# A four-layer graph network on one core: table splits moved into the spline passes, layer norms by row groups inside the products, output stored by groups

## The chip, the cores and the metric

The kernel runs on one core of a Trainium2 chip. The time is device time of one execution in microseconds; before the change the median of three runs is 13837.99 us (13837.48 to 13842.67). The engines are PE (matrix products), DVE (vector), ACT (scalar), POOL (GpSimd, which here issues the gathers), and SP, which issues plain DMAs.

## The reference

6250 nodes with 64 features, 200000 edges sorted by destination. Four layers, each followed by a residual and a layer norm over the 64 features:

```python
x = layernorm(x + spline(x))      # two spline convolutions: h0 = x@w[0], h1 = x@w[1],
                                  # mean over incoming edges of (1-u)*h0[src] + u*h1[src], + x@root + bias
x = layernorm(x + attention(x))   # sigmoid attention; sum, mean and max over both edge ends; concat @ weight
x = layernorm(x + gcn(x))         # three graph convolutions with relu; concat with x @ lw
x = layernorm(x + softmax_att(x)) # softmax attention over incoming edges; + x
# layernorm(x) = (x - mean) / sqrt(var + 1e-5), per node
```

## The kernel before, in words

Nodes lie as 128 partitions x 49 rows (J = 49, tile `xs`, [128, 49, 64] f32), edges as 128 partitions x 1568 steps. Program text is split in blocks (`nc.Block()`): inside a block each engine runs its own list in the order in which it was written, and all engines meet at its end. `Chain` makes every DVE step wait for the one before it.

**Spline pass** (`spline_pass`, called with k = 0 and k = 1). 98 rounds of 16 edges per partition. In a round POOL issues 14 row gathers (L548) into one of two `msg` buffers; the other two rows are looked up on PE from the node table, held as three bf16 parts (`x_parts`) that sum to the f32 value. ACT weighs the rows (L583), then DVE chains 16 running sums (L761) and builds the one-hot masks of the next round. ACT hands POOL the indices of a round (L566, `stage_index`) once the round two back is chained and ranked. Ahead of the rounds DVE runs a setup of its own (L707 to L720) and PE a first look-up of 42 products.

**Ahead of the first pass** a block of its own makes keys (L2183 to L2187, `turn_keys`), splits the table `xs` into `x_parts` (`split_wide`, L819 and L821: cast, subtract, cast, subtract, cast), and makes the carry masks (L359 to L366). Ahead of the second pass the same split of `h` stands in the fetch block, after the product that makes `h`.

**Fetch block** (`complete_and_fetch`). POOL gathers the finished sums by 49 gathers (L279), seven to a group; beside it `dense` computes products.

**`dense`** works through seven groups of seven rows. ACT copies the group's rows (L173), PE turns them (L210), DVE copies them out of PSUM (L128), PE multiplies (L222, L226), DVE adds the bias (L136). PE's list is turn(i+1), multiply(i), turn(i+2), multiply(i+1) and so on. With `prepare`, DVE first prepares the group's rows (L2211 for the spline's mean, L2528 to L2532 for the softmax) and ACT's copy waits for that; DVE's list is prepare(i), copy_out(i), add_bias(i-1). Without it ACT's list holds the copies up to two groups ahead of the product.

**Layer norm** (`layer_norm`) is a block of its own after each layer's last `dense`: eight DVE steps over all 49 rows (L430 to L440) with one square root on ACT (L447) in their midst. At the end `finish` stores `xs` to `out` with three DMAs (L1964).

Of the kernel before, what the change touches and what calls it, by code (L numbers as in the profile page):

```python
# [26 lines left out]
C = 64  # L27
# [48 lines left out]
def flat(ap):  # L76
    return ap.rearrange("p a b -> p (a b)")
# [5 lines left out]

def dense(nc, sig, xs, weights, out, width, store=None, bias=None, block=None, scope=None, prepare=None, ready=0, pack=None):

# [6 lines left out]
    with ExitStack() as ctx:  # L92
# [17 lines left out]
        dve_s = sig["dve_step"]  # L110
        dve_base, prepared = dve_s.base, [0]
        copied, turned, turned_sb, product, saved, moved = (sig[n] for n in ("copied", "turned", "turned_sb", "product", "saved", "moved"))
# [8 lines left out]
        @block.vector  # L121
        def _(dve):
            def copy_out(i, b):
                dve.wait_ge(turned.sem, turned.base + i + 1)

                dve.wait_ge(product.sem, product.base + i - 1)
                for k in range(K):
                    ins = nc.vector.tensor_copy(flat(xt[k][b][:]), flat(tp[k][0:pack[k] * k_dims[k], 0:len(starts[k]), :]))  # L128
                ins.then_inc(turned_sb.sem, 1)

            def add_bias(i, b):
                if bias is None:
# [5 lines left out]
            if prepare:  # L138
                step = Chain(dve, dve_s.sem, dve_base)
                for i in range(GROUPS):  # L140
                    prepare(dve, step, i, slice(i * G, (i + 1) * G))
                    prepared[0] = (step.n - dve_base) // (i + 1)
                    copy_out(i, i % 2)
                    if i:
                        add_bias(i - 1, (i - 1) % 2)
                add_bias(GROUPS - 1, 0)
                if bias is not None:
                    dve.wait_ge(saved.sem, saved.base + GROUPS)
                dve_s.base = step.n
                return  # L150
            copy_out(0, 0)
            with dve.Fori(0, GROUPS // 2) as j:
                for b in range(2):
                    copy_out(2 * j + b + 1, 1 - b)
                    add_bias(2 * j + b, b)
            add_bias(GROUPS - 1, 0)
            if bias is not None:

                dve.wait_ge(saved.sem, saved.base + GROUPS)

        @block.scalar
        def _(act):
            if ready:
                act.wait_ge(dve_s.sem, ready)

            def copy(i, b):

                act.wait_ge(turned.sem, turned.base + i - 1)
                if prepare:

                    act.wait_ge(dve_s.sem, dve_base + prepared[0] * (i + 1))
                for k in range(K):
                    ins = nc.scalar.activation(xin[k][b][:], xs[k][:, bass.ds(i * G, G), :], ACT.Copy)  # L173
                ins.then_inc(copied.sem, 1)

            def save(i, b):
# [3 lines left out]
                nc.scalar.activation(out[:, bass.ds(i * G, G), 0:width], acc[b % ACCS][:, 0:G, 0:width], ACT.Copy).then_inc(saved.sem, 1)  # L180

            if prepare:
                copy(0, 0)
# [147 lines left out]

def carry_masks(nc, sig, first, last, link, step_pen, use_pen, block=None, scope=None, ready=None):

# [3 lines left out]
    with ExitStack() as ctx:  # L337
# [3 lines left out]
        near = ctx.enter_context(nc.sbuf_tensor(f"near{uid}", [P, 2 * P], F32))  # L341
        ps = ctx.enter_context(nc.psum_tensor(f"pmask{uid}", [P, 512], F32))
        block = block or ctx.enter_context(nc.Block())
# [107 lines left out]

def spline_pass(nc, sig, table, width, edge, parts, running, final, zeros, cleared=()):

# [13 lines left out]
    with ExitStack() as ctx:  # L467
# [45 lines left out]
        INIT = 2 * per  # L513
        Q = RANKED // GROUP

        @block.sync
# [35 lines left out]
        def _(act):  # L552
# [31 lines left out]

            stage_index(0, 0)
            stage(0, 0)
# [237 lines left out]

def turn_keys(nc, sig, block, scope, key, keys):

# [3 lines left out]
    turned = scope.enter_context(nc.sbuf_tensor(f"turned_keys{uid}", [P, KEY_BLOCKS, P], F16))  # L830
    ps = scope.enter_context(nc.psum_tensor(f"p_keys{uid}", [P, 8, P], F32))
    pe_s, act_s, dve_s, moved = (sig[n] for n in ("pe_step", "act_step", "dve_step", "moved"))
# [1137 lines left out]
def gnn(nc, out, x, src, dst, u, ew, labels, label_rows, attrs, spline1, root1, bias01, spline2, root2, bias02,  # L1970
# [3 lines left out]
    with ExitStack() as ctx:  # L1974
# [200 lines left out]
        with ExitStack() as tmp:  # L2175
            h = sb("h0", [P, J, C], F32, tmp)
            with ExitStack() as made:
                wide_key, in_class = (sb(n, [P, T], F32, made) for n in ("wide_key", "in_class"))
                rest = sb("x_rest", [P, J, C], F32, made)

                def wide_keys(step):

                    step(V.tensor_scalar(in_class[:], src_hi[:, 0:T], -float(WIDE_CLASS // 2), 1.0 / WIDE_CLASS, ALU.add, ALU.mult))  # L2183
                    step(V.tensor_scalar(in_class[:], in_class[:], ROUND, None, ALU.add))
                    step(V.tensor_scalar(in_class[:], in_class[:], -ROUND, None, ALU.add))
                    step(V.scalar_tensor_tensor(wide_slot[:, 0:T], in_class[:], -float(WIDE_CLASS), src_hi[:, 0:T], ALU.mult, ALU.add))
                    step(V.scalar_tensor_tensor(wide_key[:], in_class[:], float(P), src_lo[:, 0:T], ALU.mult, ALU.add))  # L2187

                with nc.Block() as block:
                    on_vector(nc, sig, wide_keys, block)  # L2190
                    turn_keys(nc, sig, block, made, wide_key, wide_key_rows)
                    on_vector(nc, sig, lambda step: split_wide(nc, xs[:], rest, x_parts, step), block)
                    carry_masks(nc, sig, first_dst_f[:], last_dst_f[:], link, step_pen, use_pen, block, made)
            for k in range(2):
# [3 lines left out]
                if k == 0:  # L2198
                    edge |= {"extra": ew_s, "dst_lo": dst_lo, "dst_hi": dst_hi, "count": cnt_dst}
                spline_pass(nc, sig, x_rows if k == 0 else h_rows, width, edge, x_parts, running[width], final, zeros,  # L2200
                            cleared=() if k == 0 else (steps(begun_x), steps(begun_s)))
                with ExitStack() as fetch:
                    if k == 0:
                        node_ranges(nc, sig, cnt_dst, begin_dst, end_dst, first_at)
                    agg_k, own = sb(f"agg0_{k}", [P, J, width], F32, fetch), sb(f"own{k}", [P, J, C], F32, fetch)
                    rest = sb("h_rest", [P, J, C], F32, fetch) if k == 0 else None

                    def mean(dve, step, g, cut):
# [8 lines left out]
                    def beside(block, scope):  # L2217

                        dense(nc, sig, [node_rows], [w_root[k][:]], own, C, bias=b0[0][:] if k == 0 else y, block=block, scope=scope)
                        if k == 0:  # L2220

                            on_vector(nc, sig, inverse_degree, block)
                            dense(nc, sig, [agg_k[:, :, 0:2 * C]], [w_knots[0][:]], h, C, nodes(h_rows), bias=own, block=block, scope=scope, prepare=mean)
                            on_vector(nc, sig, lambda step: split_wide(nc, h[:], rest, x_parts, step), block)

                            def keep_and_residual(step):
# [5 lines left out]
                        else:  # L2232

                            node_ranges(nc, sig, cnt_src, begin_src, end_src, None, block, scope)
                            moves(nc, sig, later_weights, block)
                            dense(nc, sig, [agg_k], [w_knots[1][:]], y, C, bias=own, block=block, scope=scope, prepare=mean)
# [4 lines left out]
        src_key = rank  # L2241

        def finish():
# [7 lines left out]
        with ExitStack() as tmp:  # L2251
# [133 lines left out]
            with ExitStack() as rows:  # L2385
# [23 lines left out]
                combine(agg_src, 0, LABELS, 0, r_src, comb_src)  # L2409
            dense(nc, sig, [comb_src, comb_lab], [w_src[:], flat(w_lab[:])], y, C, bias=y, pack=(1, GROUP_SLOTS))  # L2410
            layer_norm(nc, sig, y, xs)
        if stop == 1:
# [3 lines left out]
        with ExitStack() as tmp:  # L2416
# [47 lines left out]
            on_vector(nc, sig, lambda step: relu(step, x4))  # L2464
            dense(nc, sig, [x4], [flat(lws1_two[:])], y, C, bias=y, pack=(2,))
            layer_norm(nc, sig, y, xs)
        if stop == 2:
# [3 lines left out]
        with ExitStack() as tmp:  # L2471
# [62 lines left out]
            def after(block, scope):  # L2534

                on_vector(nc, sig, lambda step: step(V.tensor_tensor(twice[:], xs[:], xs[:], ALU.add)), block)
                dense(nc, sig, [attr_sum], [wes[:]], y, C, bias=y, block=block, scope=scope, prepare=normalised)
# [3 lines left out]
            layer_norm(nc, sig, y, xs)  # L2541

        finish()

# [48 lines left out]
```

## Time and profile before

| | us |
|---|---|
| profiled execution, its own time | 13855.51 |
| span of its trace | 13853.5 |
| median of the three timed runs | 13837.99 |
| busy: PE, DVE, POOL, ACT | 10100.9, 10122.8, 9526.1, 4380.8 |
| share of the span: PE, DVE, POOL, ACT | 73%, 73%, 69%, 32% |
| first spline pass, first to last gather issued | 71.2 to 1830.2 |
| second spline pass, first to last gather issued | 1979.9 to 3733.7 |
| layer norms, start of the first step | 3846.2, 8535.5, 12063.9, 13827.0 |

A row of the timeline has the start in us, the busy time in us, the engine, the line of the program, the operation, what it writes and reads, how many instructions are merged, and in brackets the idle time of the engine before it with what ended that idle time. No engine is busy in all of the span, so the change has to be read where its steps stand.

### The profile page before, as it was taken

The numbers are of one execution on the slowest core, as the hardware profiler recorded it, in microseconds if no ns is written. First come the engines' busy times: TensorE is split into PE (matmuls) and PEld (weight loads), VectorE is DVE, ScalarE is ACT, GpSimd is POOL, SyncE is SP. The second block draws the span as 40 slices with busy tenths as digits, with TensorE's granted clock in tenths as the row PEclk, the third lists the DMA queues.
The fourth block names the chain that finished last, engine by engine and source line by source line (L and its number), as shares of the span: only waits on it lengthen the run. The fifth ranks groups of instructions, "written<-read, shape, count | busy, mean of one in ns | idle before, by whom it ended". The sixth has DMA issues, their size and how long they took to land. (4 is left out here: it accounts for less than half of the span.)

```text
span 13853.5 us, 232972 instructions
## 1 busy us (share of the span) xinstructions
PE 10100.9 (73%) x69204; PEld 6182.5 (45%) x69204; DVE 10122.8 (73%) x24127; ACT 4380.8 (32%) x14847; POOL 9526.1 (69%) x9691
## 2 busy tenths in 40 slices
PE   6777767777755555555654555996996999879996
PEld 3444444444422222222221114996996555534443
DVE  8888866666666666666666996775775777678887
ACT  3444434444423333333333331111111111123332
POOL 6777757777767777777777003776776777577776
PEclk9888878888867777777776666998998999789998
DMA  2333323333323333333333773221221222123332
GB/s 87 87 90 87 87 72 120 116 117 120 106 68 90 95 92 90 97 90 92 95 90 107 280 273 99 48 48 38 48 48 37 50 49 49 34 69 85 87 86 67
DMA packets 648150, 1243.57 MB, mean 90 GB/s; under 512 B 211522, under 2 KB 395879, under 8 KB 597507
## 3 DMA queue, kind: packets, MB, share of 16 engines
q1 hardware_dynamic: 322624, 900.74, 18.8%
q0 software_dynamic: 311136, 280.43, 11.4%
q10 hardware_dynamic: 14337, 61.82, 1.2%
q8 instruction: 18, 0.29, 0.0%
q14 instruction: 35, 0.28, 0.0%
HBM read 475.76 MB, written 768.08 MB: 90 GB/s over the span
## 5 line engine op out<-in xcount | busy, mean ns | idle before, releaser
L997 PE MATMUL p_slots<-part,one_lo 128*128 128x208 bf16 (+1 forms) x27048 | 3058.9, 276 | 226.9 <-DVE one_lo L1015 225.4
L957 POOL DMA_INDIRECT rows<-gcn_table,index x2450 | 2420.7, 988 | 893.6 <-issue 730.4
L997 PEld LDWEIGHTS p_slots<-part,one_lo 128*128 128x128 bf16 x27048 | 2467.5, 98 | 818.2 <-DVE one_lo L1015 265.3
L1306 PE MATMUL a_p_slots<-att_part,a_one_lo 128*128 128x455 bf16 x8232 | 1753.1, 378 | 294.5 <-DVE a_one_lo L1329 294.4
L614 PE MATMUL p_slots<-x_part,key_lo 128*128 128x448 bf16 x8316 | 1870.4, 387 | 67.9 <-DVE key_lo L720 46.2
L1238 POOL DMA_INDIRECT sent<-a_out_rows,a_place x1568 | 1581.8, 1009 | 483.2 <-issue 477.0
L548 POOL DMA_INDIRECT msg<-x_rows,index x1372 | 1313.5, 957 | 511.3 <-issue 438.5
L548 POOL DMA_INDIRECT msg<-h_rows,index x1372 | 1315.7, 959 | 498.3 <-issue 428.7
L761 DVE SCALAR_TENSOR_TENSOR run<-run,keep,msg 128x129 f32<-128x129 f32 (+1 forms) x3136 | 1112.9, 355 | 620.6 <-ACT msg L583 516.0
L1733 PE MATMUL e_p_slots<-soft_part,e_one_lo 128*128 128x455 bf16 x7203 | 1428.2, 358 | 109.2 <-DVE e_one_lo L1756 109.2
L1229 POOL DMA_INDIRECT a_rows<-att_table,a_index x1176 | 1201.9, 1022 | 365.4 <-issue 328.9
L1690 POOL DMA_INDIRECT e_rows<-soft_table,e_index x1225 | 1163.2, 950 | 393.8 <-issue 348.7
L1306 PEld LDWEIGHTS a_p_slots<-att_part,a_one_lo 128*128 128x128 bf16 x8232 | 835.3, 102 | 1313.5 <-DVE a_one_lo L1329 438.0
L614 PEld LDWEIGHTS p_slots<-x_part,key_lo 128*128 128x128 bf16 x8316 | 860.2, 106 | 930.7 <-issue 279.4
L1322 PE MATMUL a_p_label<-w_labels,a_label 128*128 128x512 f32 x392 | 359.1, 1070 | 1227.9 <-DMA a_label_row<-in_label_rows 1227.9
L1733 PEld LDWEIGHTS e_p_slots<-soft_part,e_one_lo 128*128 128x128 bf16 x7203 | 701.6, 98 | 802.2 <-DVE e_one_lo L1756 130.7
L1404 DVE TENSOR_TENSOR y<-y,a_rows 128x1024 f32<-128x1024 f32 x98 | 121.3, 1238 | 1177.9 <-DMA a_rows<-att_table,a_index 1177.7
L1045 DVE TENSOR_TENSOR picked<-p_slots,one_hi 128x832 f32<-128x832 f32 (+1 forms) x588 | 706.3, 1201 | 315.9 <-PE p_slots L997 309.8
L583 ACT ACTIVATE msg<-msg,weight 128x64 f32<-128x64 f32 x3136 | 779.2, 338 | 198.1 <-DMA msg<-h_rows,index 190.7
L1322 PEld LDWEIGHTS a_p_label<-w_labels,a_label 128*128 128x128 f32 x392 | 113.8, 320 | 1369.8 <-issue 1369.5
L1048 DVE TENSOR_REDUCE rows<-picked 128x64 f32<-128x832 f32 (+1 forms) x588 | 702.4, 1195 | 10.2
L1256 ACT COPY a_index<-src_i 128x12 int32 (+1 forms) x100 | 20.1, 201 | 2131.2 <-DMA a_rows<-att_table,a_index 2057.1
(468 smaller groups left out, 17362.5 us busy)
## 6 DMA issues: line engine op xcount, KB each, us to landing
running_dst<-a_run SPq DMA_DIRECT2D x98, 1600.0 KB
running_src<-s_run SPq DMA_DIRECT2D x98, 1600.0 KB
running<-run SPq DMA_DIRECT2D x98, 1032.0 KB
running<-run SPq DMA_DIRECT2D x98, 1024.0 KB
running<-e_run_rows SPq DMA_DIRECT2D x98, 656.0 KB
s_rows<-sent ACTq DMA_DIRECT2D x98, 584.0 KB, 7.0
begun_x<-zeros SPq DMA_DIRECT2D x98, 512.0 KB
a_xdst<-begun_x SPq DMA_DIRECT2D x98, 512.0 KB
```

The lines of the kernel that those rows point to most:

```text
L548: pool.indirect_dma_start(out=msg[h][:, K + k, 0:C], out_offset=None, in_=table, in_offset=offsets(index[h][:, k:k + 1])).then_inc(gathere ...
L583: nc.scalar.activation(msg[h][:, k, C:2 * C], msg[h][:, k, 0:C], ACT.Copy, scale=weight[h][:, k:k + 1]).then_inc(weighed, 1)
L614: ins = nc.tensor.matmul(p_slots[:, k, 0:C * WIDE_CLASS], key_lo[h][:, c, e:e + P], flat(part[:, c, :, :]), start=c == 0 and part_no == 0, ...
L761: step(nc.vector.scalar_tensor_tensor(run[h][:, k, :], before, keep[h][:, k:k + 1], msg[h][:, k, :], ALU.mult, ALU.add))
L957: pool.indirect_dma_start(out=rows[h][:, KS[h] + k, :], out_offset=None, in_=table, in_offset=offsets(index[h][:, k:k + 1])).then_inc(gath ...
L997: ins = nc.tensor.matmul(to, one_lo[h][:, q, e:e + P], flat(part[:, q, :, :]), start=q == 0 and part_no == 0, stop=q == CLASSES - 1 and pa ...
L1045: step(nc.vector.tensor_tensor(picked[g][:, 0:many, :, :], slots(g, many), mask, ALU.mult))
L1229: pool.indirect_dma_start(out=rows[h][:, K + k, :], out_offset=None, in_=table, in_offset=offsets(index[h][:, k:k + 1])).then_inc(gathered ...
L1238: pool.indirect_dma_start(out=sent, out_offset=offsets(place[h][:, k:k + 1]), in_=out_rows[h][:, k, :], in_offset=None).then_inc(scattered ...
L1306: ins = nc.tensor.matmul(p_slots[g][:, k, 0:Z * WIDE_CLASS], one_lo[h][:, q, e:e + P], flat(part[:, q, :, :]), start=q == 0 and part_no == ...
L1690: pool.indirect_dma_start(out=rows[h][:, KS[h] + k, :], out_offset=None, in_=table, in_offset=offsets(index[h][:, k:k + 1])).then_inc(gath ...
L1733: ins = nc.tensor.matmul(p_slots[g][:, k, 0:Z * WIDE_CLASS], one_lo[h][:, q, e:e + P], flat(part[:, q, :, :]), start=q == 0 and part_no == ...
```

## The change

Three edits.

1. The block ahead of the first spline pass is gone. Its steps become `first_steps`, which `spline_pass` calls inside its own block, after ACT has staged the first round's indices and before the pass's own lists. The split of `h` leaves the fetch block and becomes `second_steps` in the same place of the second pass. Keys and rests are written into tiles that are idle at that time (`run`, `y`, `xs`), and PSUM tiles of the pass are shared.
2. The four `layer_norm` blocks are gone. `dense` takes `finish`, a `NormGroups`: after add_bias(i-1), DVE waits for that add and runs the eight norm steps on the group's seven rows; ACT's list becomes copy(0), copy(1), sqrt(0), copy(2), sqrt(1), and so on.
3. The last norm's groups are stored as they are made: SP waits for each group's last step and issues two or three DMAs for it. `finish` is no longer called at the end.

```diff
             if prepare or finish:
                 step = Chain(dve, dve_s.sem, dve_base)
                 for i in range(GROUPS):
+                    if prepare:
                         prepare(dve, step, i, slice(i * G, (i + 1) * G))
                     copy_out(i, i % 2)
                     if i:
                         add_bias(i - 1, (i - 1) % 2)
+                        finish_group(step, i - 1)
                 add_bias(GROUPS - 1, 0)
+                finish_group(step, GROUPS - 1)
...
+            if finish:                                        # ACT's list
+                for i in range(GROUPS):
+                    if prepare:
+                        act.wait_ge(dve_s.sem, prepared_at[i])
+                    copy(i, i % 2, known=True)
+                    if i:
+                        finish.on_scalar(act, i - 1, slice((i - 1) * G, i * G))
+                finish.on_scalar(act, GROUPS - 1, slice((GROUPS - 1) * G, J))
...
+    def on_vector(self, dve, step, g, cut):
+        step(V.tensor_reduce(s[:, cut], y[:, cut, :], AX.X, ALU.add))
+        step(V.tensor_scalar(s[:, cut], s[:, cut], 1.0 / C, None, ALU.mult))
+        step(V.tensor_tensor(y[:, cut, :], y[:, cut, :], spread(s[:, cut], C), ALU.subtract))
+        step(V.tensor_tensor(sq[:], y[:, cut, :], y[:, cut, :], ALU.mult))
+        step(V.tensor_reduce(s[:, cut], sq[:], AX.X, ALU.add))
+        step(V.tensor_scalar(s[:, cut], s[:, cut], 1.0 / C, 1e-5, ALU.mult, ALU.add))
+        dve.wait_ge(self.act_s.sem, self.act_s.base + g + 1)
+        step(V.reciprocal(s[:, cut], std[:, cut]))
+        step(V.tensor_tensor(out[:, cut, :], y[:, cut, :], spread(s[:, cut], C), ALU.mult))
...
+        @block.scalar                                         # spline_pass
+        def _(act):
+            nc.scalar.copy(index[0][:], edge["src"][:, K:B]).then_inc(indexed[0], 1)
+        prepare(block, ctx, p_same, p_look, run)
...
+            def first_steps(block, scope, ps, ps_mask, spare):
+                wide_key, in_class = (flat(t[:])[:, 0:T] for t in spare)
+                on_vector(nc, sig, lambda step: wide_keys(step, wide_key, in_class), block)
+                turn_keys(nc, sig, block, scope, wide_key, wide_key_rows, ...)
+                on_vector(nc, sig, lambda step: split_wide(nc, xs[:], y, x_parts, step), block)
+                carry_masks(nc, sig, first_dst_f[:], last_dst_f[:], link, step_pen, use_pen, block, scope, ...)
+            def second_steps(block, scope, *_):
+                on_vector(nc, sig, lambda step: split_wide(nc, h[:], xs, x_parts, step), block)
...
-            layer_norm(nc, sig, y, xs)                        # four of these
...
+                @block.sync                                   # after the last dense
+                def _(sp):
+                    for g, made in enumerate(norm.normed):
+                        sp.wait_ge(dve_s.sem, made)
+                        for to, of in out_group(slice(g * GROUP_SLOTS, (g + 1) * GROUP_SLOTS)):
+                            sp.dma_start(to, of).then_inc(moved.sem, 16)
-        finish()
```

In the first and the last layer `finish` goes to a `dense` with `prepare`, beside the gathers of a fetch block; in the second and the third it goes to a `dense` without `prepare`, in a block without gathers.

## Rows read from the trace of the kernel before

**Rows 1.** Timeline, start of the first spline pass, DVE, POOL and ACT.

```profile
70.05 0.29 DVE L707 COPY p_iota<-iota 128x128 f32<-128x128 f32 x1 [0.53 <-PEq L2189]
71.16 1.11 POOL L548 DMA_INDIRECT msg<-x_rows,index  x1 [64.88 <-ACT index L566]
...
109.14 3.92 ACT L583 ACTIVATE msg<-msg,weight 128x64 f32<-128x64 f32 x16
```

**Rows 2.** Second pass: who waited for L548 (us, times); timeline DVE, ACT, POOL.

```profile
  ACT msg L583: 190.7, 94
...
1947.13 5.45 DVE L819 CAST x_part<-h 128x3136 bf16<-128x3136 f32 x1 [0.23 <-DVE h L136]
...
2007.91 0.20 ACT L566 COPY index<-src_i 128x14 int32 x1
...
2015.15 0.95 POOL L548 DMA_INDIRECT msg<-h_rows,index  x1 [0.31 <-issue]
```

**Rows 3.** Timeline of DVE: the whole norms of the first and the last layer.

```profile
3845.08 0.62 DVE L136 TENSOR_TENSOR y<-acc,own 128x448 f32<-128x448 f32 x1 [3.40 <-PE acc L226]
...
3861.35 3.43 DVE L440 TENSOR_TENSOR xs<-y,lnsum 128x3136 f32<-128x3136 f32 x1
...
13841.62 0.47 DVE L439 RECIPROCAL lnsum<-lnstd 128x49 f32<-128x49 f32 x1 [0.38 <-ACT lnstd L447]
```

**Rows 4.** Last fetch block, DVE: timeline, and one line of its waits (us, times, longest).

```profile
13770.37 0.21 DVE L2528 TENSOR_SCALAR r_src<-agg 128x7 f32<-128x7 f32 x1 [3.35 <-DMA agg<-running,end_dst]
13770.61 0.20 DVE L2529 RECIPROCAL r_src<-r_src 128x7 f32<-128x7 f32 x1
13770.85 0.62 DVE L2530 TENSOR_TENSOR y<-agg,r_src 128x448 f32<-128x448 f32 x1
...
13825.85 0.63 DVE L136 TENSOR_TENSOR y<-acc,y 128x448 f32<-128x448 f32 x1 [3.40 <-PE acc L226]
...
DVE r_src L2528 <- DMA agg<-running,end_dst: 16.2, 7, 9.9
```

**Rows 5.** Waits, first layer's last product, 3790 to 3846 (us, times, longest).

```profile
DVE xt L128 <- issue: 18.6, 6, 3.2
DVE y L136 <- PE acc L226: 13.8, 7, 3.4
```

**Rows 6.** Timeline, second layer's last product: PE, ACT, DVE, and its norm's end.

```profile
8510.69 1.94 PE L210 MATMUL tp<-ident,xin 128*128 128x128 f32 x8 [1.47 <-DVE xt L128]
8512.42 1.70 PE L220 MATMUL acc<-w_lab,xt 112*128 112x448 f32 x2
8512.77 1.14 ACT L173 ACTIVATE xin<-agg_dst 128x896 f32 x2 [2.28 <-PE tp L210]
8516.41 0.62 DVE L136 TENSOR_TENSOR y<-acc,y 128x448 f32 x1 [2.36 <-PE acc L222]
...
8550.58 3.43 DVE L440 TENSOR_TENSOR xs<-y,lnsum 128x3136 f32<-128x3136 f32 x1
```

**Rows 7.** Timeline, third layer's last product: ACT, PE, DVE, and its norm's end.

```profile
12050.07 0.58 ACT L173 ACTIVATE xin<-x 128x448 f32 x1 [0.91 <-PE tp L210]
12051.68 1.91 PE L226 MATMUL acc<-lws_two,xt 128*128 128x128 f32 x8
12053.76 0.62 DVE L136 TENSOR_TENSOR y<-acc,y 128x448 f32 x1 [1.05 <-PE acc L226]
...
12079.03 3.43 DVE L440 TENSOR_TENSOR xs<-y,lnsum 128x3136 f32<-128x3136 f32 x1
```

**Rows 8.** Windows: stretch, length; busy PE, PEld, DVE, ACT, POOL; PEclk, DMA share, GB/s.

```profile
3790.00:3846.00 56.00, 32.59 (x147) 31.11 (x147) 19.92 (x25) 6.64 (x7) 21.89 (x22) 0.50 0.10 27
8516.00:8535.00 19.00, 18.27 (x139) 15.89 (x137) 10.82 (x17) 3.41 (x6) 0.00 (x0) 1.00 0.00 0
```

**Rows 9.** Timeline, end of the kernel: the stores of the output.

```profile
13846.03 2.02 SPq L1964 DMA_DIRECT2D out<-xs  x3
```

**Rows 10.** Timeline of POOL, a row scatter beside a split on DVE.

```profile
3882.72 5.34 POOL L1100 DMA_INDIRECT begun_x<-xs,first_at  x1 [0.30 <-issue]
```

More of the change, by code:

```diff
@@ L81, in offsets, with dense @@
     return bass.IndirectOffsetOnAxis(ap=ap, axis=0)
-def dense(nc, sig, xs, weights, out, width, store=None, bias=None, block=None, scope=None, prepare=None, ready=0, pack=None):
+def dense(nc, sig, xs, weights, out, width, store=None, bias=None, block=None, scope=None, prepare=None, ready=0, pack=None, finish=None):
     G = GROUP_SLOTS
@@ L164, in _, with copy @@
                 act.wait_ge(dve_s.sem, ready)
-            def copy(i, b):
+            def copy(i, b, known=False):
                 act.wait_ge(turned.sem, turned.base + i - 1)
-                if prepare:
+                if prepare and not known:
                     act.wait_ge(dve_s.sem, dve_base + prepared[0] * (i + 1))
@@ L329, in repeat, with carry_masks @@
     return ap.unsqueeze(1).broadcast_to([ap.shape[0], n, ap.shape[1]])
-def carry_masks(nc, sig, first, last, link, step_pen, use_pen, block=None, scope=None, ready=None):
+def carry_masks(nc, sig, first, last, link, step_pen, use_pen, block=None, scope=None, ready=None, ps=None):
     with ExitStack() as ctx:
@@ L449, in layer_norm, with __init__, on_scalar, close @@
         act_s.base += len(cuts)
-def spline_pass(nc, sig, table, width, edge, parts, running, final, zeros, cleared=()):
+class NormGroups:
+    def __init__(self, nc, sig, y, out, scope):
+        uid = nc.next_id()
+        self.nc, self.act_s, self.dve_s, self.y, self.out = nc, sig["act_step"], sig["dve_step"], y, out
+        self.s = scope.enter_context(nc.sbuf_tensor(f"ngsum{uid}", [P, J], F32))
+        self.sq = scope.enter_context(nc.sbuf_tensor(f"ngsq{uid}", [P, GROUP_SLOTS, C], F32))
+        self.std = scope.enter_context(nc.sbuf_tensor(f"ngstd{uid}", [P, J], F32))
+        self.varied, self.normed = [], []
+    def on_vector(self, dve, step, g, cut):
+        V, y, out, s, sq, std = self.nc.vector, self.y, self.out, self.s, self.sq, self.std
+        step(V.tensor_reduce(s[:, cut], y[:, cut, :], AX.X, ALU.add))
[4 more added lines that the diff above has]
+        step(V.tensor_scalar(s[:, cut], s[:, cut], 1.0 / C, 1e-5, ALU.mult, ALU.add))
+        self.varied.append(step.n)
+        dve.wait_ge(self.act_s.sem, self.act_s.base + g + 1)
+        step(V.reciprocal(s[:, cut], std[:, cut]))
+        step(V.tensor_tensor(out[:, cut, :], y[:, cut, :], spread(s[:, cut], C), ALU.mult))
+        self.normed.append(step.n)
+    def on_scalar(self, act, g, cut):
+        act.wait_ge(self.dve_s.sem, self.varied[g])
+        self.nc.scalar.activation(self.std[:, cut], self.s[:, cut], ACT.Sqrt).then_inc(self.act_s.sem, 1)
+    def close(self):
+        self.act_s.base += J // GROUP_SLOTS
+def spline_pass(nc, sig, table, width, edge, parts, running, final, zeros, prepare, cleared=()):
     count, ranked, extra = "count" in edge, edge["ranked"], "extra" in edge
@@ L2176, in gnn @@
             h = sb("h0", [P, J, C], F32, tmp)
[L2177 to L2193, printed above, removed]
@@ new lines, in wide_keys @@
+            def wide_keys(step, wide_key, in_class):
+                step(V.tensor_scalar(in_class[:], src_hi[:, 0:T], -float(WIDE_CLASS // 2), 1.0 / WIDE_CLASS, ALU.add, ALU.mult))
+                step(V.tensor_scalar(in_class[:], in_class[:], ROUND, None, ALU.add))
+                step(V.tensor_scalar(in_class[:], in_class[:], -ROUND, None, ALU.add))
+                step(V.scalar_tensor_tensor(wide_slot[:, 0:T], in_class[:], -float(WIDE_CLASS), src_hi[:, 0:T], ALU.mult, ALU.add))
+                step(V.scalar_tensor_tensor(wide_key[:], in_class[:], float(P), src_lo[:, 0:T], ALU.mult, ALU.add))
@@ L2199, in gnn @@
                     edge |= {"extra": ew_s, "dst_lo": dst_lo, "dst_hi": dst_hi, "count": cnt_dst}
[L2200 removed]
+                spline_pass(nc, sig, x_rows if k == 0 else h_rows, width, edge, x_parts, running[width], final, zeros, second_steps if k else first_steps,
                             cleared=() if k == 0 else (steps(begun_x), steps(begun_s)))
@@ L2235, in beside, with out_group @@
                             moves(nc, sig, later_weights, block)
-                            dense(nc, sig, [agg_k], [w_knots[1][:]], y, C, bias=own, block=block, scope=scope, prepare=mean)
+                            dense(nc, sig, [agg_k], [w_knots[1][:]], y, C, bias=own, block=block, scope=scope, prepare=mean, finish=NormGroups(nc, sig, y, xs, scope))
                     complete_and_fetch(nc, sig, carries, final, width, width, fix_dst, running[width], end_dst, agg_k, beside=beside, groups=groups)
-            layer_norm(nc, sig, y, xs)
         l0.close()
         src_key = rank
+        def out_group(cut):
+            last = min(cut.stop, REST)
+            yield out[0:EVEN * J, :].rearrange("(p j) c -> p j c", j=J)[:, cut, :], xs[0:EVEN, cut, :]
+            yield out[EVEN * J:LAST * J, :].rearrange("(p j) c -> p j c", j=J)[:, cut, :], xs[EVEN:LAST, cut, :]
+            if last > cut.start:
+                yield out[LAST * J + cut.start:LAST * J + last, :].unsqueeze(0), xs[LAST:LAST + 1, cut.start:last, :]
         def finish():
@@ L2409, in gnn @@
                 combine(agg_src, 0, LABELS, 0, r_src, comb_src)
-            dense(nc, sig, [comb_src, comb_lab], [w_src[:], flat(w_lab[:])], y, C, bias=y, pack=(1, GROUP_SLOTS))
-            layer_norm(nc, sig, y, xs)
+            dense(nc, sig, [comb_src, comb_lab], [w_src[:], flat(w_lab[:])], y, C, bias=y, pack=(1, GROUP_SLOTS), finish=NormGroups(nc, sig, y, xs, tmp))
         if stop == 1:
@@ L2464, in gnn @@
             on_vector(nc, sig, lambda step: relu(step, x4))
-            dense(nc, sig, [x4], [flat(lws1_two[:])], y, C, bias=y, pack=(2,))
-            layer_norm(nc, sig, y, xs)
+            dense(nc, sig, [x4], [flat(lws1_two[:])], y, C, bias=y, pack=(2,), finish=NormGroups(nc, sig, y, xs, tmp))
         if stop == 2:
@@ L2536, in after @@
                 on_vector(nc, sig, lambda step: step(V.tensor_tensor(twice[:], xs[:], xs[:], ALU.add)), block)
-                dense(nc, sig, [attr_sum], [wes[:]], y, C, bias=y, block=block, scope=scope, prepare=normalised)
+                norm = NormGroups(nc, sig, y, xs, scope)
+                dense(nc, sig, [attr_sum], [wes[:]], y, C, bias=y, block=block, scope=scope, prepare=normalised, finish=norm)
+                moved, dve_s = sig["moved"], sig["dve_step"]
+                @block.sync
+                def _(sp):
+                    n = 0
+                    for g, made in enumerate(norm.normed):
+                        sp.wait_ge(dve_s.sem, made)
+                        for to, of in out_group(slice(g * GROUP_SLOTS, (g + 1) * GROUP_SLOTS)):
+                            sp.dma_start(to, of).then_inc(moved.sem, 16)
+                            n += 16
+                    sp.wait_ge(moved.sem, moved.base + n)
+                    moved.base += n
             twice = sb("twice", [P, J, C], F32, tmp)
             complete_softmax(nc, sig, link, final, fix_dst, running[C + 2 + EDIM], end_dst, agg, groups, after)
-            layer_norm(nc, sig, y, xs)
-        finish()
 def kernel(**inputs):
```

28 lines of the change are left out of this document (18 added, 10 removed).

## The prediction

> **What bounds the kernel now.** I read the page's slices first (no engine is busy all the time), then the timeline at the places of the edits, because each edit is worth only what its own stage waits for.
>
> The first spline pass does not wait for its gathers. POOL's first gather starts at 71.16, but in the second round ACT weighs all 16 rows in one piece, with no wait for a transfer among them [rows 1]. Each round is set by the circle ACT, PE, DVE. In the second pass ACT waited 94 times, 190.7 us in all, for gathered rows [rows 2]: there POOL sets the pace. At the norms DVE alone works: from the end of the last bias add to the norm's end are 3864.78 - 3845.70 = 19.1 us, block change included [rows 3]. In the products ahead of the norms the engines hand work round in a ring, each waiting for the next.
>
> **Part 1, splits and masks beside the first gathers.** In the first pass they stay on DVE in the same order ahead of the same setup, and the setup and the first look-up on PE stand ahead of the first chain as before. What goes is the block change, 0.53 [rows 1], and about 0.1 of waits on staging: -0.6. The gathers come earlier, but nobody waits for them. Bounds: a gain as in the second pass if the rounds did wait (-7.5), a loss of 2 if the splits ran slower beside gathers.
>
> In the second pass the split of five steps of about 5.47 (27.4 us) [rows 2] moves past the block change. DVE's sum stays, so its setup ends at the same moment within 1 us. POOL gains: its first 14 gathers run beside the split. The second 14 need indices that ACT stages only when the setup is done, so they run beside the first look-up and chain. The third 14 need indices that ACT hands over behind the first round's ranks, at 2007.91 before, about 0.6 earlier after; POOL reached them at 2015.15 [rows 2]. So POOL leads by 2015.15 - 2007.4 = 7.7, and as it sets this pass, the lead stays to its end. I take -7.5, for the splits cost a little beside gathers; the bounds are 0 (the lead is lost to other waits) and -17.6 (the whole first round).
>
> The moved steps issue one DMA, the store of the keys, with SP's wait for it ahead of SP's loads of the first keys; the setup used those only behind the split, 27 us later. POOL's own list has nothing in it ahead of the gathers.
>
> A gather beside a split can be held. A scatter that fell on a subtract of this kind took 5.34 [rows 10]. Two such in the first 14 gathers end them some 10 us later, still ahead of the setup's end: no cost.
>
> **Part 2, the norm of a group.** DVE's list per group grows by F. From rows: wait on its own add 0.23 [rows 2]; four steps over 448 elements (two sums, subtract, square) at 0.62 + 0.04 = 0.66 [rows 4] (in the whole norm the five steps over 3136 fill nearly all of 19.1, so sums cost what products cost); two small steps at 0.24; the round over ACT 0.34, from 0.38 for 49 columns [rows 3]; reciprocal 0.24 and last product 0.62 [rows 4]. F = 4.55. ACT's root ends 3.6 after the add, 0.95 before F's end. Seven groups make 31.9 us of DVE against 19.1: the change gains only where F falls into time in which DVE idles now. It does not. DVE idles between prepare(i) and copy_out(i), 18.6 / 6 = 3.1, and between copy_out(i) and add_bias(i-1), 1.7 [rows 5], but F stands behind add_bias(i-1) and ahead of prepare(i+1), where it has no gap; and DVE's list runs in order.
>
> First layer: groups 0 to 4 add 5 x 4.55 = 22.75; group 5's F covers the 3.40 that the last add waited [rows 3], so +1.15; group 6 adds 4.55. 28.45 - 19.1 = **+9.4**. Bounds +6 (F of 4.1) and +12.
>
> Last layer: the same, but groups 2 to 6 waited for gathers, 16.2 - 9.9 - 3.4 = 2.9 in all [rows 4], and F takes that up: 28.45 - 2.9 - 19.1 = **+6.5**.
>
> Second layer, without prepare: here the order closes a ring. ACT's copy(i+1) is queued behind sqrt(i-1); PE's turn(i+1) waits for that copy, and multiply(i) is queued behind turn(i+1) on PE; add_bias(i) waits for it, and F(i) for that. From one root to the next: copy 1.14 and hand-overs 0.17, turn to multiply 8512.42 - 8510.69 = 1.73, multiply to add 8516.41 - 8512.42 = 3.99, add 0.62, to the next root 3.6 [rows 6]: 11.25. The first add still ends at 8517.03, its root at 8520.6; five rings 56.25; then 0.95, the last add 0.66 and F: 8583.0. Before, the norm ended at 8554.01 [rows 6]. **+29.0**.
>
> PE's clock decides part of this. In the loop of before PE ran at the full level, 1.00, with hardly a gap; in the first layer's loop, with waits, at 0.50, that is 1.2 of 2.4 GHz [rows 8]. With PE idle for about half of each ring I take the low level. At the high one 2.75 less a ring: +15. If the multiply of the rows was already partly fast, up to +34.
>
> Third layer, the same ring: copy 0.58 + 0.02, copy's end to multiply 12051.68 - 12050.65 = 1.03, multiply to add 2.08, add 0.62, root 3.6 [rows 7]: 7.93. First add's end 12054.38, root 12057.98, five rings 39.65, then 6.16: 12103.8 against 12082.46: **+21.3**; at the high level +14.
>
> **Part 3, the stores.** The norm ended at 13841.62 + 0.47 + 0.03 + 3.42 = 13845.54 [rows 3], the span at 13853.5: 7.96, of which 0.49 is the block change, 2.02 the issue [rows 9], 5.45 data and end. After, only a seventh of the data and the issue of two DMAs stand behind the last group. No row shows that tail; it lies between 2.0 (issue alone) and 7.96. I take 4.3, nearer the low end as the data shrinks most: **-3.7**. The earlier groups' issues, 2.0 each, fit into 12.7 us a group on an idle SP.
>
> **Sum.** 9.4 + 6.5 + 29.0 + 21.3 - 3.7 - 0.6 - 7.5 = +54.4 on the profiled execution's own 13855.51, 13909.9 there. That execution lies 17.5 above the median of the runs, so for a timed run 13838 + 54 = **13892 us**.
>
> **A rule weighed.** What the rows show: subtract and product beside gathers take 0.62 and the next step follows at once [rows 4], while the gather is the one that is held [rows 10]. The Trainium skill (SBUF — State Buffer, "Who interferes with whom") says that a DVE instruction with two SBUF inputs and a GpSimd instruction that reads SBUF lock each other out, and that whichever comes first keeps the other waiting whole. The trace agrees for gathers held by DVE and shows no DVE step held by a gather. By the rule the other half would be a rival, below.
>
> **Rivals.**
> - *PE stays fast in the rings of the second and third layer.* For it: it rose to 1.00 there. Against: half the time idle. 54.4 - 13.8 - 7 = +34: 13872.
> - *DVE steps wait for gathers.* Some 19 two-input steps come to lie beside gathers (four in the splits, fifteen in groups of the first and last layers); each waiting a whole gather of 1.11 [rows 1] makes +21: 13913. Against: rows 4.
> - *The norm steps fit into DVE's idle time after all* (not slower). One mechanism, in `dense`: if F overlaps the 3.1 + 1.7 that DVE idles per group, which it does as soon as F is under 4.8 and PE and ACT run ahead during it, each fetch block pays only 1.15 + 4.55 - 19.1 = -13.4. In the second and third layers DVE's own work grows by 31.9 - 19.1 = 12.8, and between nothing and all of that shows; half is 6.4 each. With -3.7 for the stores and -8.1 for the passes: -26.8 + 12.8 - 11.8 = -26: 13812. For it: F is just under 4.8. Against: the lists' order, from which no engine can run ahead.
> - *The first pass does gain from early gathers*, the change doing there what it says: another -7, 13885.
>
> **How the numbers follow.** My forecast 0.70, PE fast 0.12, waiting for gathers 0.05, norms hidden 0.09, first pass gains 0.04. 0.2% is 28 us, about what a measurement of this kernel can tell from no change. Faster by more: the better part of the hidden norms, 0.04. Within it: the rest of that case and the low edge of PE fast, 0.12. Slower 0.84. The forecast's own range, from its bounds, is 13876 to 13906; down to the fast PE with its smaller terms and up to the waits it is 13858 to 13914.
>
> **What would show it.** Right: from one root to the next some 11 us in the second layer's last product, 8 in the third's, and in the fetch blocks 4.5 more a group than before; PE's clock near 0.50 in all four; the first pass shorter by no more than 2 us; in the second pass the first gathers beside the split, the second 14 from the setup's end, the third about 8 us nearer to the first chain, and the pass some 7 shorter; `out` issued in seven groups, with a tail of about 4 after the last norm step. Wrong: norm steps that run between prepare(i) and copy_out(i), ACT copies ahead of the roots, a first pass shorter by several us, or DVE steps beside gathers that are longer or later than 0.66 apart.

## The result and the profile after

The changed kernel takes 13876.00 us (median of 11 runs, 13873.28 to 13880.88), the kernel before in the same session 13838.76 (11 runs, 13834.59 to 13844.97): ratio 1.0027, interval 1.0017 to 1.0036, +37 us. The forecast was 13892, +54, with a range of 13858 to 13914.

The profiled execution of after took 13880.88, its span is 13879.1; of before, 13855.51 and 13853.5. That pair differs by 25 only, because executions of one kernel differ by up to some 30 us (13837 to 13867 for one of the kernels below), most of it in the long gather passes. So single passes are compared over all traces of this study, and only short stretches pair by pair.

**The first pass.** Timeline of after, against [rows 1]: ACT's first copy of indices now comes ahead of the splits, the first gather starts at 33.02 instead of 71.16, and a gather that starts beside a subtract of the split is held (5.89 us; the gathers beside the casts take 0.94).

```profile
33.02 1.58 POOL L608 DMA_INDIRECT msg<-x_rows,index  x1 [26.75 <-ACT index L572]
...
43.07 5.45 DVE L880 TENSOR_TENSOR y<-xs,x_part 128x3136 f32<-128x3136 f32 x1
43.39 5.89 POOL L608 DMA_INDIRECT msg<-x_rows,index  x1 [0.30 <-issue]
...
69.72 0.29 DVE L766 COPY p_iota<-iota 128x128 f32<-128x128 f32 x1 [0.23 <-DVE use_pen L386]
```

The setup starts 0.33 earlier than before. The first chain starts at 91.71 against 92.30. That looks like the -0.6 of the forecast, but in the kernels below that share this start it begins anywhere from 91.80 to 92.84, so the 0.6 is not shown.

**The second pass.** Timeline of after, one line of its waits, and the first chain of before, against [rows 2]:

```profile
1945.87 0.94 POOL L608 DMA_INDIRECT msg<-h_rows,index  x1 [31.60 <-ACT index L572]
...
1977.47 0.94 POOL L608 DMA_INDIRECT msg<-h_rows,index  x1 [4.91 <-ACT index L626]
...
1992.07 6.21 DVE L820 SCALAR_TENSOR_TENSOR run<-run,keep,msg 128x128 f32<-128x128 f32 x16 [1.24 <-ACT msg L643]
...
2000.63 0.20 ACT L626 COPY index<-src_i 128x14 int32 x1
2001.63 0.94 POOL L608 DMA_INDIRECT msg<-h_rows,index  x1 [6.99 <-ACT index L626]
```
```profile
ACT msg L643 <- DMA msg<-h_rows,index: 181.2, 91, 4.4
```
```profile
1999.35 6.17 DVE L761 SCALAR_TENSOR_TENSOR run<-run,keep,msg 128x128 f32<-128x128 f32 x16 [1.23 <-ACT msg L583]
```

POOL now waits 6.99 us for the third round's indices, where before it was behind them. The third 14 gathers start 2001.63 - 1992.07 = 9.6 after the start of the first chain; before, 2015.15 - 1999.35 = 15.8: 6.2 nearer, where the forecast had about 8. ACT's waits for gathered rows, 181.2 against 190.7, say nothing here: kernels below that have the same second pass show 179.0 to 194.3.

**A group's norm.** Timeline of DVE in the first layer's last product, group 0, against [rows 3, 5], and below it two adds of before:

```profile
3785.15 0.62 DVE L136 TENSOR_TENSOR y<-acc,own 128x448 f32<-128x448 f32 x1 [1.73 <-PE acc L245]
3785.81 0.62 DVE L485 TENSOR_REDUCE ngsum<-y 128x7 f32<-128x448 f32 x1
3786.46 0.17 DVE L486 TENSOR_SCALAR ngsum<-ngsum 128x7 f32<-128x7 f32 x1
...
3789.15 0.20 DVE L494 RECIPROCAL ngsum<-ngstd 128x7 f32<-128x7 f32 x1 [0.34 <-ACT ngstd L500]
3789.39 0.62 DVE L495 TENSOR_TENSOR xs<-y,ngsum 128x448 f32<-128x448 f32 x1
3790.05 1.09 DVE L2270 TENSOR_TENSOR agg<-agg,r_dst 128x896 f32<-128x896 f32 x1
...
3796.91 0.62 DVE L136 TENSOR_TENSOR y<-acc,own 128x448 f32<-128x448 f32 x1 [1.73 <-PE acc L245]
```
```profile
3803.33 0.62 DVE L136 TENSOR_TENSOR y<-acc,own 128x448 f32<-128x448 f32 x1 [1.73 <-PE acc L226]
...
3810.84 0.62 DVE L136 TENSOR_TENSOR y<-acc,own 128x448 f32<-128x448 f32 x1 [1.74 <-PE acc L226]
```

From the add's end (3785.77) to the last product's end (3790.01) are 4.24 us, and the next group's preparing follows at once. From add to add are 11.76; before, 7.51 here and 7.55 in the mean of the loop.

**The ring.** Timeline of ACT, PE and DVE in the second layer, one turn of the ring, against [rows 6], and below it one of the third layer, against [rows 7]:

```profile
8519.45 0.21 ACT L500 ACTIVATE ngstd<-ngsum 128x7 f32<-128x7 f32 x1 [9.50 <-DVE ngsum L490]
8519.57 1.12 ACT L182 ACTIVATE xin<-agg_dst 128x896 f32<-128x896 f32 x2
8520.93 1.94 PE L229 MATMUL tp<-ident,xin 128*128 128x128 f32 x8 [5.21 <-ACT xin L182]
8522.66 1.70 PE L239 MATMUL acc<-w_lab,xt 112*128 112x448 f32 x2
8526.30 0.62 DVE L136 TENSOR_TENSOR y<-acc,y 128x448 f32<-128x448 f32 x1 [2.06 <-PE acc L241]
8530.01 0.21 ACT L500 ACTIVATE ngstd<-ngsum 128x7 f32<-128x7 f32 x1 [9.32 <-DVE ngsum L490]
...
12077.23 0.21 ACT L500 ACTIVATE ngstd<-ngsum 128x7 f32<-128x7 f32 x1 [6.68 <-DVE ngsum L490]
12077.35 0.56 ACT L182 ACTIVATE xin<-x 128x448 f32<-128x448 f32 x1
12084.68 0.21 ACT L500 ACTIVATE ngstd<-ngsum 128x7 f32<-128x7 f32 x1 [6.77 <-DVE ngsum L490]
```

A root here is the small ACT step that takes the square root of a group (L500). The copy stands 0.12 behind the root, never ahead of it: the order of ACT's list closes the ring. The ring takes 10.56 us here, 10.2 to 10.75 over all five, and 7.35 to 7.45 in the third layer. PE idles 5.21 us in it ahead of the turn. Windows of after, one ring each, against [rows 8] (columns as there):

```profile
8508.50:8519.30 10.80, 5.62 (x24) 4.68 (x24) 5.63 (x12) 1.23 (x3) 0.00 (x0) 0.66 0.01 2
8519.30:8529.90 10.60, 5.34 (x24) 4.41 (x24) 5.62 (x12) 1.23 (x3) 0.00 (x0) 0.66 0.00 0
```

**The end.** The last norm step and the stores of after, against [rows 9]:

```profile
13809.79 67.52 SPq L2608 DMA_DIRECT2D out<-xs  x18
...
13875.87 0.63 DVE L495 TENSOR_TENSOR xs<-y,ngsum 128x448 f32<-128x448 f32 x1
```

From the last product's end, 13876.50, to the end of the span are 2.6 us; before, 7.96.

Stage by stage, each measured inside its own trace, from an event ahead of the edit to the norm's end. The last sum of a pass is the copy of its running sums into `final`.

| stage | before | after | measured | forecast |
|---|---|---|---|---|
| first layer, last sum of the pass to norm's end | 117.83 | 124.67 | +6.8 | +9.4 |
| second layer, first combining product to norm's end | 57.99 | 83.00 | +25.0 | +29.0 |
| third layer, relu to norm's end | 36.64 | 54.53 | +17.9 | +21.3 |
| last layer, last sum of the pass to norm's end | 110.16 | 113.73 | +3.6 | +6.5 |
| norm's end to the end of the span | 7.96 | 2.6 | -5.4 | -3.7 |

Together +47.9 against +62.5; the passes (forecast -8.1) need the experiments.

### The profile page after: what moved, and what is told of

It reads as the page before. It is cut to its first block and busy times, and to the rows that moved or that the text cites. A ratio compares the mean times of both kernels' runs of the same rounds, so it can differ in the third digit from the quotient of the medians.

```text
span 13879.1 us, 233063 instructions
## 1 busy us (share of the span) xinstructions
PE 10115.4 (73%) x69204; PEld 6191.7 (45%) x69204; DVE 10145.0 (73%) x24319; ACT 4383.6 (32%) x14871; POOL 9534.7 (69%) x9691
## 5 line engine op out<-in xcount | busy, mean ns | idle before, releaser
L643 ACT ACTIVATE msg<-msg,weight 128x64 f32<-128x64 f32 x3136 | 778.9, 337 | 185.3 <-DMA msg<-h_rows,index 181.2
L1108 DVE TENSOR_REDUCE rows<-picked 128x64 f32<-128x832 f32 (+1 forms) x588 | 702.8, 1195 | 10.1
```

The lines of the kernel that those rows point to most:

```text
L643: nc.scalar.activation(msg[h][:, k, C:2 * C], msg[h][:, k, 0:C], ACT.Copy, scale=weight[h][:, k:k + 1]).then_inc(weighed, 1)
```

## The experiments

Eight kernels in two sets, each compared with the kernel before, run in turn with it. Beside splits alone, roots behind the copies, the norm in DVE's gap and the whole norms in the middle layers it took 13855.52 (33 runs); beside the other four, 13835.60 (28 runs). Where an expectation counts from 13838 or 13876, read the difference. The intervals reach some 12 us to either side, so a difference of a few us is read from the stages in the traces, and the timed figure beside it can only agree or not.

**Splits alone.** The four whole norms and the old stores are back.

```diff
-dense(..., finish=NormGroups(nc, sig, y, xs, ...))      # four places
+dense(...)
+layer_norm(nc, sig, y, xs)
```

> Only the splits, keys and masks are moved into the passes; the four norms are whole blocks and the output is stored at the end, as before. My theory (the first pass does not wait for gathers, the second is paced by POOL): first pass -0.6, second -7.5, so 13830 against a median of 13838 for the kernel before. Rival, the two traces read one against the other: the last sum of the first pass came 6.4 us earlier and the second pass took 11.3 us less, so -17.7 and 13821; then early gathers help the first pass too. If the 6.4 is only how one execution of a long pass differs from another, the time stays near 13830 and the first pass of this trace ends anywhere within some 6 us.

Measured 13848.90: -6.6, ratio 0.9996 (0.9987 to 1.0005). That agrees with the step from 13838 to 13830. The interval, -18 to +7, holds zero and, at its edge, the -17.7 of the two traces, so the next two kernels have to tell.

**Only the first move; and both moves with the gathers held.**

```diff
-spline_pass(..., second_steps if k else first_steps, ...)
+spline_pass(..., (lambda *_: None) if k else first_steps, ...)  # split of h back in the fetch block
```

> Of the moves into the passes only the first (keys, split of xs, masks); the split of h stands in the fetch block as before; norms and stores as before. My theory (nobody in the first pass waits for its gathers): -0.6 against the kernel before, within 2 us of it. Rival (the first pass gains from its early gathers): -4 or more, and the second move is then worth less than 3 of the 6.6 that both gave.

```diff
-        @block.scalar                          # ahead of the splits
-        def _(act):
-            nc.scalar.copy(index[0][:], edge["src"][:, K:B]).then_inc(indexed[0], 1)
...
+            act.wait_ge(stepped, 1)            # ACT's list: DVE has begun the setup
+            nc.scalar.copy(index[0][:], edge["src"][:, K:B]).then_inc(indexed[0], 1)
             stage(0, 0)
```

> Splits, keys and masks inside the passes, norms and stores as before (the kernel with the splits alone), but ACT hands POOL the first round's indices only when DVE has begun the setup behind the splits, in both passes. My theory (the gain is POOL's lead in the second pass, nothing else): the lead goes, and of -6.6 only the block changes are left, -1 against the kernel before. Rival (the gain is from the block change and the overlap of other engines' work, or is had in the first pass): -4 or more.

Measured 13835.01, -0.6 (0.9999, 0.9990 to 1.0008), for the first move only, and 13836.84, +1.2 (1.0001, 0.9992 to 1.0010), with the gathers held. With them held, POOL starts as late as before. Timeline of that kernel, second pass:

```profile
1977.60 0.20 ACT L642 COPY index<-src_i 128x14 int32<-128x14 int32 x1 [41.80 <-DVE p_iota L764]
1978.63 0.94 POOL L604 DMA_INDIRECT msg<-h_rows,index  x1 [59.57 <-ACT index L642]
```

From the first pass's last sum to the second's, the kernels without POOL's lead (before, first move only, held) took 1898.4, 1893.1 and 1894.0; the seven with it 1884.7 to 1892.0, mean 1888.1. The means differ by 7.0, and the two sets don't overlap, if only by 1.1. Before's trace is of a long execution, 13855.51 where the median was 13837.99. The gap is as large with like beside like. The norm in DVE's gap and the whole norms in the middle layers (both below) ran beside a kernel before of 13855, and their traces are no shorter than their medians: 1891.8 and 1892.0 against the 1898.4. In the means of the others it is 1886.6 against 1893.5. In all seven kernels with the lead POOL waits 5.6 to 7.0 us for the third round's indices, and in the three without it does not wait: the lead is the gain.

The first pass, first chain to last sum, took 1749.7 to 1755.2 in the eight kernels with early gathers and 1756.2 and 1754.2 in the two without. The means differ by 3.3, within the spread of the eight. Whether anything in the first pass waits for gathers, the waits of its rounds show: of ACT's waits between 95 and 1840, in before, in after and in both kernels of this part, none is for a gather; the largest in before is

```profile
ACT weight L554 <- DVE rank L776: 310.9, 97, 3.7
```

So the early gathers have nothing to give there, and the -5.8 between the first passes of before and after is one execution against another.

**Roots behind the copies,** in the second and third layers only:

```diff
-copy(0), copy(1), root(0), copy(2), root(1), ...       # ACT's list without prepare, in short
+copy(0), copy(1), copy(2), root(0), copy(3), root(1), ...
```

> The changed kernel, with only ACT's list altered in the products of the second and third layers: copies run two groups ahead of the roots. My theory (the ring from root to root through the queued copy is what costs there): DVE's own list sets the pace, copy out 1.3 + add 0.66 + norm 4.24 = 6.2 us a group in the second layer instead of 10.4, and 5.6 instead of 7.4 in the third; so about -21 and -9 over five rings, 13846 against 13876. Rival (what costs is DVE's own longer work and PE's low clock, not the order): the groups stay at 9 to 10 and 7 us, and the time within 5 us of 13876.

Measured 13861.90, +6.4 (1.0006, 0.9997 to 1.0015), where +8 was expected and after has +37. The roots, timeline of ACT in the second layer:

```profile
8508.74 0.21 ACT L509 ACTIVATE ngstd<-ngsum 128x7 f32<-128x7 f32 x1 [4.86 <-DVE ngsum L499]
...
8514.85 0.21 ACT L509 ACTIVATE ngstd<-ngsum 128x7 f32<-128x7 f32 x1 [4.87 <-DVE ngsum L499]
...
8520.94 0.21 ACT L509 ACTIVATE ngstd<-ngsum 128x7 f32<-128x7 f32 x1 [4.86 <-DVE ngsum L499]
```

They are 6.1 us apart instead of 10.4, which is DVE's own list, the 0.34 of its wait for the root included; 5.5 instead of 7.4 in the third layer. PE's level hardly matters in this order. Windows of one group each, from the second and the third layer:

```profile
8508.70:8514.80 6.10, 4.91 (x39) 4.29 (x37) 5.48 (x12) 1.24 (x3) 0.00 (x0) 1.00 0.00 0
12047.20:12052.70 5.50, 2.80 (x12) 2.53 (x12) 4.88 (x10) 0.67 (x2) 0.00 (x0) 0.50 0.00 0
```

At 0.50 the group of the third layer takes the same 5.5 as the one ahead of it at 0.79, and in the second layer 6.1 is kept at 0.62; only the last group there, at 0.50 with PE busy throughout, takes 6.55. The two stages take 61.7 and 45.1 instead of 83.0 and 54.5. What is left over the kernel before, 3.7 and 8.4, I put down to DVE's longer list; no run shows it apart, and the second layer's stage with a whole norm differs by as much as 2.5 between traces.

**The norm in DVE's gap,** in the fetch blocks only:

```diff
 prepare(i)                      # DVE's list with prepare, in short
+norm(i - 2)
 copy_out(i); add_bias(i - 1)
-norm(i - 1)
```

> The changed kernel, with only the place of a group's norm steps altered in the products of the fetch blocks (first and last layer): they run one group later, between preparing the rows of a group and copying out its turned rows, where DVE idled 3.1 us; ACT's root moves with them. My theory (the norm steps cost there because they stand where DVE has no gap): a group takes about 8 us instead of 11.8 in the first layer and the pace of the gathers, 8.8, in the last; about -18 each, 13840 against 13876. Rival (a group's norm of 4.24 is longer than the gap, and the next copy and turn start late in turn): the gain is only the gap of 3.1 less the new lateness, under 10 us in each, 13860.

Measured 13857.71, +2.2 (1.0002, 0.9993 to 1.0011): with after at +37 that is -35, as my theory had it. Timeline of DVE in the first layer:

```profile
3810.56 0.62 DVE L136 TENSOR_TENSOR y<-acc,own 128x448 f32<-128x448 f32 x1 [0.55 <-PE acc L252]
3811.10 1.08 DVE L2277 TENSOR_TENSOR agg<-agg,r_dst 128x896 f32<-128x896 f32 x1
3812.22 0.62 DVE L492 TENSOR_REDUCE ngsum<-y 128x7 f32<-128x448 f32 x1
...
3816.47 1.09 DVE L128 COPY xt<-tp 128x896 f32<-128x896 f32 x1
3817.95 0.62 DVE L136 TENSOR_TENSOR y<-acc,own 128x448 f32<-128x448 f32 x1 [0.39 <-PE acc L252]
```

A group takes 7.4 to 7.5 us, a little less than the 7.55 that it took without any norm: the copy of the turned rows no longer waits, and the add waits some 0.5 instead of 1.7. First layer 103.0 (after 124.7, before 117.8), last layer 98.1 (113.7, 110.2): -21.7 and -15.6 where about -18 each was expected. In the last layer a group takes 9.2 to 9.6, not 8.8.

**Whole norms in the second and third layers,** the rest as changed (two of the four edits of the first experiment).

> The changed kernel with the whole norm as a block of its own, as before, in the second and third layers, and their products as before; everything else as changed. My theory: the stages are additive, so what the traces show there, +25.0 and +17.9, goes: 13833 against 13876, and both kernels' second and third layers look alike. By the forecast's own terms, 29.0 + 21.3, it would be 13826. Rival (part of the loss there is given back in the passes that follow, which start later): less than 35 us come back, above 13841.

Measured 13853.65, -1.9 (0.9998, 0.9989 to 1.0007): against +37 that is 39 of the 42.9. With the intervals as wide as they are, this does not tell 39 from the rival's 35. The stages do better: they take 59.9 and 37.3 instead of 83.0 and 54.5, so 40 of the 42.9 are gone in the two layers themselves. Nearly all of the loss was made there; that none of it is given back in the passes behind agrees with the time, but is not shown to a few us.

**PE kept busy in the rings.**

```diff
 multiply(2 * j + b, b)
+for _ in range(20): nc.tensor.transpose(filled[:, 0:P], sig["ident"][:], sig["ident"][:])
```

> The changed kernel, with 20 extra turns of a constant into an unused PSUM tile behind each product of the second and third layers' last products, in time in which PE idles; nothing waits for them. My theory (PE's low level is part of the ring's price): PE rises to 1.00 and stays, turns of a group take 1.06 instead of 1.94, and a ring some 8.5 us instead of 10.4 in the second layer, 6.4 instead of 7.4 in the third; -10 and -5 in the two stages, about 24 us above the kernel before instead of 37. Rival (PE's level is not on the ring): rings within 0.3 us of 10.4 and 7.4.

Measured 13866.44, +30.8 (1.0022, 1.0013 to 1.0031), between the +24 of my theory and the +37 of after. Timeline of PE in this kernel's second layer, and windows of one ring each:

```profile
8508.54 1.06 PE L230 MATMUL tp<-ident,xin 128*128 128x128 f32 x8 [1.83 <-ACT xin L183]
...
8517.08 1.06 PE L230 MATMUL tp<-ident,xin 128*128 128x128 f32 x8 [3.02 <-ACT xin L183]
...
8525.52 1.49 PE L230 MATMUL tp<-ident,xin 128*128 128x128 f32 x8 [2.93 <-ACT xin L183]
```
```profile
8507.00:8515.50 8.50, 5.52 (x44) 4.93 (x44) 5.63 (x12) 1.23 (x3) 0.00 (x0) 1.00 0.00 0
8515.50:8524.00 8.50, 5.52 (x44) 4.93 (x44) 5.53 (x12) 1.24 (x3) 0.00 (x0) 1.00 0.00 0
8524.00:8534.00 10.00, 7.18 (x44) 6.16 (x44) 5.50 (x11) 1.23 (x3) 0.00 (x0) 0.83 0.00 0
```

Where 1.00 was granted, a ring took 8.44 and 8.54 us; then the level fell within the turn, and the next three took 10.1 to 10.2. In the third layer three rings at 1.00 took 6.07 to 6.17 and two at 0.77 and 0.76 took 7.35 and 7.26. The two stages became shorter by 4.8 and 3.9. So PE's level is on the ring and is worth about 2 us of 10.4 and 1.3 of 7.4. It counts only because the order has put PE on the path: with the roots behind the copies the groups kept their 6.1 and 5.5 at lower levels too, all but one.

**All together.** Splits in the passes, norm in DVE's gap in the fetch blocks, whole norms in the second and third layers, stores by groups.

> Splits in the passes, grouped norms in the fetch blocks with the norm steps in DVE's gap, whole norms in the second and third layers, output stored by groups. My theory (stages are additive): passes -6.6 as with the splits alone, first layer 103.0 - 117.8 = -14.8, last layer 98.1 - 110.2 = -12.1, tail 2.6 - 8.0 = -5.4, together -39 against the kernel before. Rival (what is gained at one stage is given back in the passes behind it): less than -25.

Measured 13795.55, -40.1, ratio 0.9970 (0.9958 to 0.9982). In its trace the first layer takes 102.0, the last 98.2 and the tail 2.7, as summed. The stages add up, and this version beats both kernels; the interval, -58 to -25, ends where the rival begins.

## Why the prediction was right, and where its sizes were off

The direction, the two rings and the placing of the norm steps held; the sum of the terms came out at 47.9 - 6.6 = +41 instead of +54, with +37 timed. The 4 us between these two are not explained. The time alone would not have settled it: 13876 is the low end of the forecast's own range, 13876 to 13906, and only 4 from the 13872 of the rival with a fast PE. The rings, stage by stage, settle it. All four layers' terms were too large and none too small, so the errors added up instead of cancelling. In the forecast's own steps:

- *F.* Forecast 4.55, measured 4.24 and 0.04 to the next step. The mis-sized part is in the main the wait on its own add: 0.23 was taken from a step of another kind [rows 2], but the first sum starts 0.04 behind the add; the small steps make up the rest. In seven groups that is about 2 of the 2.6 and 2.9 that the first and last layers fell short.
- *Rings.* Forecast 11.25 and 7.93, measured 10.56 and 7.4. In the turn shown the root ends 3.30 after the add's end, not 3.6 (the same 0.2, and small steps at a pitch of 0.21 instead of 0.24); product to add took 3.64, not 3.99, where the windows show the level above the low one; copy and hand-overs 1.27, not 1.31. That the order closes the ring is shown by the roots behind the copies.
- *PE's level.* I took the low one. The turns did run at it (1.94 as in [rows 6]); the mean of a ring was 0.66 in the second layer and mostly 0.50 in the third. The rival of a fast PE was therefore a small part true. The prediction gives no working for its price of 2.75 a ring; the filled kernel shows about 2, from 10.4 to 8.5. That 11.25 - 2.75 is also 8.5 is luck: both were too large by about as much.
- *Tail.* Forecast 4.3, measured 2.6, near the issue-only bound of 2.0. How the 2.6 divides into issue and data, the rows don't show.
- *Passes.* Forecast -8.1, timed -6.6 with an interval that holds zero, and 7.0 by the lengths of the second pass. For the second pass the mechanism held, POOL's lead, with 7.0 for 7.5; the -0.6 of the first is too small to be seen in any run, but that nobody waits for gathers there is shown by ACT's waits. The prediction had read that off a single round.
- *Norm steps hidden in DVE's idle time.* False for this order, as argued. But F was short enough: once the steps stood in the gap, a group of the first layer took no longer than without them, and the stage lost 14.8 against before, of the 19.1 of a whole norm. What is left is the last two groups, which have no gap behind them.
- *DVE steps waiting for gathers.* Not seen. The norm steps of the first layer's fetch block take 0.62 to 0.63 and follow at once, and the four subtracts of the splits take 5.45 each. Three of the four start while a gather is under way; timeline of after:

```profile
1949.61 0.95 POOL L608 DMA_INDIRECT msg<-h_rows,index  x1 [0.30 <-issue]
1950.36 5.45 DVE L880 TENSOR_TENSOR xs<-h,x_part 128x3136 f32<-128x3136 f32 x1
1950.86 5.71 POOL L608 DMA_INDIRECT msg<-h_rows,index  x1 [0.30 <-issue]
```

  The first gather lasts until 1950.56. The subtract starts 0.2 ahead of that, right behind its cast, and is no longer than the others; the gather that starts after it is held. The other half of the rule of the Trainium skill (SBUF — State Buffer, "Who interferes with whom"), that a DVE step coming second waits, is not borne out by these rows; the half in which the gather waits is (5.89 for the one at 43.39).

## What to carry to other kernels

Work that is spread over the rounds of a loop is priced by where it stands in each engine's list: here the same eight steps made the second layer 25 us or 4 us longer than a whole norm, by one place in ACT's list, and the first layer 7 us longer or 15 shorter, by one place in DVE's. Look for the place in which the engine idles now, and follow each new hand-over to what is queued behind it on the other engine. A small step queued ahead of a copy that feeds the next round ties two rounds into a ring, and an engine's clock then counts in a place where it had slack.

## What the runs showed of the hardware

PE's level moved inside one ring. In after it is 0.50 while the turn of the ring at 8531.39 runs (1.94 us), 0.74 over the stretch of its products and 0.71 in the stretch that follows, in which PE does nothing; the next turn is at the low level again. Timeline windows of after:

```profile
8531.00:8533.40 2.40, 2.02 (x9) 2.04 (x10) 0.18 (x1) 0.24 (x2) 0.00 (x0) 0.50 0.00 0
8533.40:8537.00 3.60, 3.22 (x16) 2.27 (x15) 1.63 (x3) 0.00 (x0) 0.00 (x0) 0.74 0.00 0
8537.00:8541.00 4.00, 0.00 (x0) 0.00 (x0) 3.42 (x9) 0.65 (x2) 0.00 (x0) 0.71 0.00 0
```
